# A decoder layer on one core: key rows fetched in sequence, routing constants loaded earlier, more banks for value tiles, squared lengths in column tiles

### What does this kernel compute?

```python
x = x + gated_linear_attention(layernorm(x))       # 4 blocks of 512 tokens, chunks of 128
# cross attention, 16 heads of 16
Q = layernorm(x) @ W_q.T + b_q
K = ctx @ W_k.T + b_k                              # 1601 keys
V = ctx @ W_v.T + b_v
x = x + softmax(Q @ K.T / sqrt(16)) @ V @ W_o.T + b_o
# experts
h = layernorm(x)
logits = -sum((h[:, None] - keys) ** 2, -1) + h @ rw.T + rb
x = x + sum over the top 4 of softmax(top logits) * expert(h)
```

### Which lines change?

Four edits. The six fetches of `k_first` (and the row of minus ones ahead of them) are no longer issued together: each waits until the one before has landed. The loads of the routing's constants move from behind the preparation to the start of the second block, and the products that need them move from the sixth attention step to the eleventh. The value tiles 8 to 12 use the banks 0, 1, 4, 5, 0 in place of 4 and 5 in turn. The squared lengths, per head a sum over two halves of the width, were two accumulating products into 16 rows; now each half goes to a column tile of its own (rows 0 to 31 and 32 to 63, eight heads in each), without accumulation, and what follows works on 64 rows. The shifts are therefore stored with two DMAs for each block of queries.

```diff
-    for k in range(KD):
-        const[:, 5, k * H:(k + 1) * H] = (k * P + p[:, None]) // HD == np.arange(H)[None, :]
+    const[:, 5, 0:32] = p[:, None] // HD == np.arange(32)[None, :]
...
-        head_of = const[:, 5, 0:KD * H].rearrange("p (k h) -> p k h", k=KD)
+        HR = 32 * KD
+        head_of = const[:, 5, 0:32]
...
-                load_key_parts(sp, k_first, 0, k_row[0])
+                for r in range(NPR):
+                    sp.wait_ge(k_row[0], 16 * (r + 1))
+                    sp.dma_start(k_first[r * HD:(r + 1) * HD],
+                                 k_dram[K_PART[r]].rearrange("(h j) n -> j h n", j=HD)[:, 0:4, 0:KEYS]).then_inc(k_row[0], 16)
...
-                        mm = pe.matmul(psum[0:H, 0, 0:KPART], head_of[:, k, :], k_sq[:, k], start=k == 0, stop=k == KD - 1)
+                        mm = pe.matmul(psum[32 * k:32 * k + 32, 0, 0:KPART], head_of, k_sq[:, k], start=True, stop=True)
...
-                    sp.dma_start(m_dram[b], shift[:, b, :]).then_inc(s_mout, 16)
+                    for k in range(KD):
+                        sp.dma_start(m_dram[b, k * H // KD:(k + 1) * H // KD], shift[32 * k:32 * k + H // KD, b, :]).then_inc(s_mout, 16)
...
+            def value_bank(kt):
+                return 4 + kt % 2 if kt < 8 else (0, 1, 4, 5, 0)[kt - 8]
...
-                        mm = pe.matmul(psum[0:H, 6, :], head_of[:, k, :], q_sq[:, k, :], start=k == 0, stop=k == KD - 1)
+                        mm = pe.matmul(psum[32 * k:32 * k + 32, 6, :], head_of, q_sq[:, k, :], start=True, stop=True)
...
                 def values(kt):
                     rows = min(P, KEYS - kt * P)
-                    if kt >= 2:
+                    if kt == 8:
+                        pe.wait_ge(q_cent, NB - 2)
+                        pe.wait_ge(q_lnv, NB - 1)
+                    elif kt > 8:
+                        pe.wait_ge(v_in, 2 * kt - 6)
+                    elif kt >= 2:
                         pe.wait_ge(v_in, 2 * kt - 2)
                     for k in range(KD):
-                        mm = pe.matmul(psum[0:rows, 4 + kt % 2, 0:D], ctx_t[:, k, kt * P:kt * P + rows], x_wv[:, k, :],
+                        mm = pe.matmul(psum[0:rows, value_bank(kt), 0:D], ctx_t[:, k, kt * P:kt * P + rows], x_wv[:, k, :],
                                        start=k == 0, stop=k == KD - 1)
...
             def _(sp):
-                prepare_sync(sp)
-                exact_sync(sp)
-                queries_out(sp)
-                sp.wait_ge(s_mout, 16 * NB)
+                sp.dma_start(x_bv, d["x_bv"].partition_broadcast(P)).then_inc(ld_bv, 16)
                 sp.dma_start(keys[:], d["f_keys"]).then_inc(l_r, 16)
                 sp.dma_start(rw[:], d["f_rw"]).then_inc(l_r, 16)
                 sp.dma_start(rb[:], d["f_rb"].partition_broadcast(P)).then_inc(l_r, 16)
                 sp.dma_start(rconst[:], d["rconst"]).then_inc(l_r, 16)
+                prepare_sync(sp)
+                exact_sync(sp)
+                queries_out(sp)
+                sp.wait_ge(s_mout, 16 * KD * NB)
...
-                        if first and n == 5:
+                        if first and n == 10:
                             key_lengths()
```

More of the change, by code:

```diff
@@ L119, in decoder_layer @@
         x_bk = sb("x_bk", [P, KD])
-        head_of = const[:, 5, 0:KD * H].rearrange("p (k h) -> p k h", k=KD)
-        k_len = sb("k_len", [H, 1])
-        k_len4 = sb("k_len4", [H, NB])
+        HR = 32 * KD
+        head_of = const[:, 5, 0:32]
+        k_len = sb("k_len", [HR, 1])
+        k_len4 = sb("k_len4", [HR, NB])
         n_dram = nc.dram_tensor("minus_ones", (P * BLK // 2,), BF16, kind="Internal").ap()
@@ L541, in longest_key @@
                     dve.wait_ge(k_lps, i + 1)
-                    dve.tensor_reduce(k_len4[:, i:i + 1], psum[0:H, 0, 0:KPART], AX_X, ALU.max).then_inc(k_lmax, 1)
+                    dve.tensor_reduce(k_len4[:, i:i + 1], psum[0:HR, 0, 0:KPART], AX_X, ALU.max).then_inc(k_lmax, 1)
                 dve.memset(eps_ln[:], LN_EPS).then_inc(set_up, 1)
@@ L850, in decoder_layer @@
             GR = KT * 4
-            q_len = pr[0:H, 0]
+            q_len = pr[0:HR, 0]
             q_sq = pr[:, 1, 0:2]
@@ L857, in decoder_layer @@
             q_bias = sbb("q_bias", [P, KD])
[L858 to L861, removed]
+            shift = sbb("shift", [HR, NB, BLK], BF16)
+            b_top = sbb("b_top", [HR, NB])
+            b_all = sbb("b_all", [HR, 1])
+            b_low = sbb("b_low", [HR, 1])
             vps, v_in, v_set, ld_bv = (sem("k_" + n) for n in ("vps", "v_in", "v_set", "ld_bv"))
@@ L884, in store_shifts @@
                     sp.wait_ge(s_shift, b + 1)
-                    sp.dma_start(m_dram[b], shift[:, b, :]).then_inc(s_mout, 16)
+                    for k in range(KD):
+                        sp.dma_start(m_dram[b, k * H // KD:(k + 1) * H // KD], shift[32 * k:32 * k + H // KD, b, :]).then_inc(s_mout, 16)
                 later = H - 4
-                sp.dma_start(x_bv, d["x_bv"].partition_broadcast(P)).then_inc(ld_bv, 16)
                 sp.dma_start(k_op[SHIFT:SHIFT + 1, 4:H], n_dram[0:later * KEYS].rearrange("(o h n) -> o h n", o=1, h=later)).then_inc(k_row[1], 16)
@@ L897, in prepare_sync @@
                 store_parts(1)
-                sp.wait_ge(s_mout, 16)
+                sp.wait_ge(s_mout, 16 * KD)
                 for g in range(4):
@@ L997, in bounds @@
                     dve.wait_ge(s_qlp, b + 1)
-                    dve.tensor_scalar(q_len[:, b, :], psum[0:H, 6, :], k_len[:, 0:1], 1e-12, ALU.mult, ALU.add).then_inc(s_qlen, 1)
+                    dve.tensor_scalar(q_len[:, b, :], psum[0:HR, 6, :], k_len[:, 0:1], 1e-12, ALU.mult, ALU.add).then_inc(s_qlen, 1)
                     dve.wait_ge(s_qlen, b + 1)
@@ L1006, in values @@
                         dve.tensor_tensor(v_pad[0:rows, kt].rearrange("p (u e j) d -> p u e j d", u=2, e=2)[:, :, e, :, HD * e:HD * e + HD],
-                                          psum[0:rows, 4 + kt % 2, 0:D].rearrange("p (u e j d) -> p u e j d", u=2, e=2, d=HD)[:, :, e],
+                                          psum[0:rows, value_bank(kt), 0:D].rearrange("p (u e j d) -> p u e j d", u=2, e=2, d=HD)[:, :, e],
                                           x_bv[0:rows].rearrange("p (u e j d) -> p u e j d", u=2, e=2, d=HD)[:, :, e], ALU.add).then_inc(v_in, 1)
@@ L1041, in prepare_vector @@
                 dve.wait_ge(s_few, 1)
-                dve.tensor_scalar(exact[:], psum[0:1, 7, 0:1], float(H) - 0.5, None, ALU.is_lt).then_inc(s_flag, 1)
+                dve.tensor_scalar(exact[:], psum[0:1, 7, 0:1], float(HR) - 0.5, None, ALU.is_lt).then_inc(s_flag, 1)
                 for kt in range(8, KT):
@@ L1109, in prepare_tensor @@
                 pe.wait_ge(s_bmax, 2)
-                pe.matmul(psum[0:1, 7, 0:1], b_low[:], ones[0:H, 0:1], start=True, stop=True).then_inc(s_few, 1)
+                pe.matmul(psum[0:1, 7, 0:1], b_low[:], ones[0:HR, 0:1], start=True, stop=True).then_inc(s_few, 1)
                 for kt in range(10, KT):
```

### What did one profiled run look like?

How to read it: one execution, slowest core, us unless ns; L and a number is a source line. 1 busy time by engine, 2 the same in 40 slices (tenths; PEclk the granted TensorE clock), 3 DMA queues, 4 the chain that set the end, 5 groups by cost and what they waited for, 6 DMA issues and landing times.

```text
span 1320.5 us, 29857 instructions
## 1 busy us (share of the span) xinstructions
PE 1237.9 (94%) x10812; PEld 830.1 (63%) x10812; DVE 418.4 (32%) x840; ACT 670.3 (51%) x1218; POOL 373.7 (28%) x402
## 2 busy tenths in 40 slices
PE   7899999989999999999990999999999999999995
PEld 2356555433333333333330899999999999999994
DVE  2687784722223522432342111111111111111111
ACT  3432441569989998999970232323333232323331
POOL 1332330000000140140146343434333343434331
PEclk9999998999999999999995999999999999999998
DMA  6111121840001000100033655647224622526223
GB/s 234 43 34 49 36 56 24 170 115 26 14 14 39 32 14 30 42 14 17 18 149 149 207 183 156 204 133 259 65 40 112 214 35 37 163 68 197 34 36 80
DMA packets 51125, 116.85 MB, mean 88 GB/s; under 512 B 11522, under 2 KB 34642, under 8 KB 43714
## 3 DMA queue, kind: packets, MB, share of 16 engines
q1 hardware_dynamic: 32676, 90.73, 21.4%
q0 software_dynamic: 18368, 24.98, 10.0%
HBM read 203.98 MB, written 23.07 MB: 172 GB/s over the span
## 4 chain that ended last, share of the span: by engine, by line
PE 73%; ACT 2%; issue 2%; DVE 1%; DMA 1%; POOL 1%; SPq 0%; POOLq 0%; DVEq 0%; ACTq 0%
PE psum L1849 21%; PE psum L1857 20%; PE psum L1733 13%; PE psum L1722 12%; ACT pr L1434 2%; PE psum L1840 1%; POOL slot_rows L1364 1%; PE psum L1084 1%; PE psum L1747 1%; PE psum L1068 1%; PE psum L1076 1%; PE psum L1776 0%; PE psum L1870 0%; PE psum L1767 0%; DMA y_rows<-q_room,idx 0%
## 5 line engine op out<-in xcount | busy, mean ns | idle before, releaser
L1434 ACT ACTIVATE pr<-psum 128x1024 f32<-128x1024 f32 (+1 forms) x416 | 383.3, 1074 | 30.3 <-PE psum L1722 30.3
L1462 ACT ACTIVATE q_room<-psum,arena 128x128 f32<-128x128 f32 x632 | 180.6, 369 | 422.2 <-PE psum L1849 422.2
L1849 PEld LDWEIGHTS psum<-q_room,arena 128*128 128x128 f32 x2528 | 294.5, 192 | 5.7 <-issue 0.9
L1849 PE MATMUL psum<-q_room,arena 128*128 128x128 f32 x2528 | 295.2, 275 | 1.2 <-DVE q_room L1678 1.2
L1857 PE MATMUL psum<-arena,q_room 128*128 128x256 f32 x1264 | 285.7, 379 | 0.0
L1857 PEld LDWEIGHTS psum<-arena,q_room 128*128 128x128 f32 x1264 | 234.1, 190 | 28.6
L1733 PE MATMUL psum<-pr,v_pad 128*32 128x512 f32 (+1 forms) x1664 | 223.0, 604 | 2.4 <-ACT pr L1434 1.8
L1384 POOL DMA_INDIRECT y_rows<-q_room,idx x79 | 125.6, 1590 | 300.9 <-DVE q_room L1687 250.7
L1722 PE MATMUL psum<-q_room,arena 97*32 97x512 bf16 (+1 forms) x2448 | 165.0, 379 | 0.0
L1722 PEld LDWEIGHTS psum<-q_room,arena 97*32 97x32 bf16 (+1 forms) x2448 | 72.4, 96 | 119.9 <-issue 88.3
L1685 DVE TENSOR_TENSOR yb<-psum,arena 128x256 f32<-128x256 f32 x79 | 33.6, 425 | 251.4 <-PE psum L1857 251.4
(11 more groups left out here) (228 smaller groups left out, 984.7 us busy)
## 6 DMA issues: line engine op xcount, KB each, us to landing
arena<-in_f_w_dram SPq DMA_DIRECT2D x81, 1028.0 KB
arena<-in_f_w_dram SPq DMA_DIRECT2D x81, 1024.0 KB
q_room<-q_parts SPq DMA_DIRECT2D x96, 64.0 KB
ekd<-ek SPq DMA_DIRECT2D x128, 32.0 KB, 1.9
arena<-k_parts SPq DMA_DIRECT2D x18, 200.1 KB, 6.9
q_parts<-arena SPq DMA_DIRECT2D x12, 256.0 KB, 4.1
k_parts<-kp SPq DMA_DIRECT2D x12, 208.0 KB, 2.3
y_rows<-ctx_t POOLq DMA_DIRECT2D x4, 512.0 KB, 3.8
```

Of the source, the lines that this page charges most:

```text
L1434: act.activation(pr[0:rows, step % 3, 2 * e:2 * e + 2, :], psum[0:rows, b:b + 2, :], ACT.Exp).then_inc(s_ex, 1)
L1462: act.activation(hid[:, a, f, :], psum[:, 2 * a + b, (f % 4) * P:(f % 4 + 1) * P], ACT.Gelu, bias=w1[:, a, KD * F + f:KD * F + f + 1]).the ...
L1849: mm = pe.matmul(psum[:, 2 * a + b, (f % 4) * P:(f % 4 + 1) * P], w1[:, a, k * F + f * P:k * F + (f + 1) * P], xgt[:, a, k, :], start=k == ...
```

### How fast was the old version?

| what | before |
|---|---|
| median of three runs | 1322.74 us |
| profiled execution | 1322.28 us, span 1320.5 us |
| mean granted clock of TensorE | 0.974 of full speed |
| TensorE products busy | 1237.9 us, 94% of the span |
| VectorE, ScalarE, GpSimd busy | 418.4, 670.3, 373.7 us |
| the first block ends, the second begins | at about 231.6 us |
| attention steps begin | at about 270 us |

### Did it help?

The edit saved 1.2% of the run time.

The changed kernel takes 1306.04 us (median of 4 runs, 1304.75 to 1309.25); beside it the kernel before took 1321.68 us. The ratio is 0.9882, with a 95% interval of 0.9861 to 0.9903: 15.6 us less, 1.2%. The profiled execution took 1309.25 us, the slowest of its four, and has a span of 1307.5 us.

The account below looks back on a forecast made before the run. The prediction took TensorE to bound the kernel where the change acts. It summed 5 + 4.5 + 4.5 + 0.5 = 14.5 us, so 1308 us from 1322.7, with a range of 1301 to 1318.

Parts of the forecast that it names:

- The column tiles: Squared lengths, eight pairs over both stages: two tiles save some 0.8 us per pair, 4.5 of 6.5 us counted.
- The burst of key-row transfers: Last block of the first stage: an instruction fetch queues behind six transfers; spreading them saves about 5 of 6 us.
- The constants: First attention steps: TensorE waits 3.5 us for routing constants; loading early saves that plus 1 us of clock, 4.5 us.
- The wider rotation of value tiles: Last five value tiles: the wider rotation takes away a wait of about 0.5 us.
- The split stores and earlier loads: Shift stores and loads: they cost SyncE some issues, off the path; no time counted.
- The strongest way to the other side: First stage's end: 9 us transfers hold its barrier some 20 us, about 1329 us; slower by over 0.5% given 0.04.
- its first two terms: Spread key-row transfers in the first stage, 5 us, and early routing constants for the first attention steps, 4.5 us.

### Why was the prediction right, and where its sizes were off?

The main cause of the 15.6 us: TensorE no longer runs out of instructions in the first stage (6.1 us by the trace), and no longer waits for the routing constants (5.1 us). With these two parts alone the kernel took 1310.1 us against 1322.4. The column tiles and the value banks add 5.8 us by the trace, and some 4 us by the times (1310.1 to 1306.0), where the intervals of the two ratios overlap.

- *The burst of key-row transfers holds back an instruction fetch; spread, it saves about 5 us.* Right, and too small. The stretch around it fell from 36.89 to 30.81 us in every run without the burst at that place, 6.1 us. Three things bear out the fetch: an instruction packet started at 204 us, as the burst ended, and landed after TensorE had stopped, where the changed kernel has it at 198; with the burst in place and only the constants moved, TensorE stopped at the same product again; and with the burst issued together, but 19 us later, it didn't stop. Of the 6.1 us the stop itself is 2.9, and the rest is the lower granted clock after it: 0.61 from 210 to 215 us, where the changed kernel has 1.00. There was no ground for counting 5 of the 6. The Trainium skill's page "Runtime: NRT & Kernel Launch", section "Instruction fetch mechanics", says that an engine's instructions come in blocks of 16 KiB over its sequencer's own DMA queue, mostly hidden; the packets agree (0.95 MB in 58 packets, 16 KB each), but the fetch was hidden only where no burst lay ahead of it. The Trainium skill's page "DMA: Bandwidth & Descriptors", section "Queues, rings and completion order", has each DMA engine take turns between its queues packet by packet, by which the fetch would have slipped in; here it came some 6 us late. The measurement decides, and where it waited no run shows.
- *The constants cost 3.5 us of waiting and about 1 us of clock, together 4.5 us.* Right in kind: 5.1 us. The clock's part was 1.6 us: after the wait, scores took 1.83 us that took 0.98 after the change, and the products with the values behind them 1.64 us that took 0.86.
- *The column tiles save 0.8 us in each of eight pairs, but only 4.5 of 6.5 us count, as VectorE and ScalarE are close behind.* The size of a pair was right (1.82 to 0.98 us, and 1.57 to 0.89 in the first stage). The discount was the step that was mis-sized: the first stage gained 2.7 us, and undoing the tiles in the second stage lengthened its preparation by 2.6 us, 5.3 us in all of the 6.1 that these pairs lost. The discount was thus 0.8 us and not 2, all of it in the second stage, where TensorE came to wait 0.3 and 0.2 us for VectorE.
- *The wider rotation of value tiles takes away about 0.5 us.* Yes, by the trace: a wait of 0.6 us ahead of the last value tiles is gone, and the preparation took 37.81 us with all but the column tiles of that stage, against 38.33 to 38.60 in the kernels without the wider rotation.
- *The split stores and earlier loads lie off the path.* Yes; no wait of TensorE in the changed kernel names them.
- *The strongest way to the other side: transfers of 9 us each outlast the stage.* It did not come about: they were issued 3.6 us apart, all within 18.4 us, and moved their last bytes at about 215 us, ahead of the second block's start at 226.1.

So the terms were short by 2.5 us (14.5 against 17.0 by the stretches). The time fell by 15.6 us; the interval of the ratio, 0.9861 to 0.9903, allows 12.8 to 18.4 us, and so 17.0 too. What the prediction didn't see is that its first two terms depend on each other: with the key rows in sequence alone the kernel gained only 4.5 us, as the wait for the constants grew from 3.5 to 5.4 us. The change moves the constants as well, so it didn't show.

What stays open: the middle of the first stage, which no edit touches, took between 148.5 and 156.7 us in the profiled executions, in step with its granted clock: 148.5 us at 0.99, 150.2 at 0.98, 151.8 and 151.9 at 0.97, 156.7 at 0.93. Why the clock fell more often in some executions no run shows. With the constants moved alone the time fell by 9.0 us where its stretch gives 5.1; in the profiled execution a middle shorter by 3.4 us makes up most of the difference, but for the executions that were not profiled this is not shown. Nor was it tried why the last shifts took longer to land.

### What carries over to other kernels?

An engine that stops in the middle of a run of short instructions, for no semaphore, may be out of instructions: look for a late packet of the instruction queue, and for a large burst of transfers around it. Here spreading the burst, or moving it to where no instruction packet was due, was worth the same (30.81 us for the stretch in both). And time by landmarks: stretches that agreed within 0.3 us in all runs with the same edit could be added up, where whole times that scatter by up to 7 us could not. A stretch in which the granted clock differs has to be set apart first: one that no edit touched varied by 8 us.

### What was not expected of the hardware?

- The stop came after exactly 11 of the 32 records of a chunk's products and lasted 2.87 us in both traces that have it. The instruction packet, started at about 204.1 us, took 1.8 us, and TensorE went on about 1.6 us after it had landed (205.9 to 207.45 us).
- With a stop of 2.87 us the granted clock was 0.71 from 205 to 210 us and 0.61 from 210 to 215, where the kernel without the stop has 1.00 in both; the stretch lost 6.1 us, about twice the stop's length.
- The store of the last shifts, 16 KB, landed in 3.33 us in the kernel before, and in 7.06 and 6.98 us in the two kernels without the stop that still loaded the constants late.
